# Last layer's self-attention: the values product as four one-head column tiles, with one bias eviction per token tile

## The diff under test

The values product of a step becomes four matmuls. Each has the 32 value columns of one head as weights and that head's 128 transposed probabilities as the moving side, and writes its own 32 partitions of the bank, at the 128 columns of the group `g`. After four groups one bank holds the whole 128x512 result of a token tile, and VectorE evicts it with one addition of the bias. The two result banks now alternate by token tile, not by step, and the output projection of tile `t` waits for the eviction of that tile alone.

```diff
             def values(i):
                 t, g = divmod(i, NG)
                 pe.wait_ge(s["p_T"], i + 1)
-                if i >= 2:
-                    pe.wait_ge(s["o_done"], i - 1)
-                pe.matmul(PB[:, 4 + i % 2, :], m.v[:, t, g * P:(g + 1) * P], m.pT[:, i % 2].rearrange("p h n -> p (h n)"),
-                          start=True, stop=True).then_inc(s["o_full"], 1)
+                if g == 0 and t >= 2:
+                    pe.wait_ge(s["o_done"], t - 1)
+                for h in range(4):
+                    last = pe.matmul(PB[h * DH:(h + 1) * DH, 4 + t % 2, g * P:(g + 1) * P],
+                                     m.v[:, t, g * P + h * DH:g * P + (h + 1) * DH], m.pT[:, i % 2, h, :], start=True, stop=True)
+                last.then_inc(s["o_full"], 1)
...
             pe.wait_ge(s["w_out_in"], 16)
-            pe.wait_ge(s["o_done"], n)
             for t in range(NT):
+                pe.wait_ge(s["o_done"], t + 1)
                 for k in range(KC):
...
-            def outputs(i):
-                t, g = divmod(i, NG)
-                dve.wait_ge(s["o_full"], i + 1)
-                for h in range(4):
-                    r = slice(h * DH, (h + 1) * DH)
-                    ins = dve.tensor_scalar(m.oT[r, g, t * P:(t + 1) * P], PB[r, 4 + i % 2, h * P:(h + 1) * P],
-                                            m.bq[r, 2, g:g + 1], None, ALU.add)
-                ins.then_inc(s["o_done"], 1)
+            def outputs(t):
+
+                dve.wait_ge(s["o_full"], NG * (t + 1))
+                dve.tensor_tensor(m.oT[:, :, t * P:(t + 1) * P], PB[:, 4 + t % 2, :].rearrange("p (g n) -> p g n", g=NG),
+                                  m.bq[:, 2, :].unsqueeze(2).to_broadcast([P, NG, P]), ALU.add).then_inc(s["o_done"], 1)
...
-                if i >= 3:
-                    outputs(i - 3)
+                if i >= 3 and (i - 2) % NG == 0:
+                    outputs((i - 3) // NG)
```

## The program it belongs to

```python
    def _L1_ffn_ref(src, in_proj_w, in_proj_b, out_w, out_b, gate_w, gate_b, w1, b1, w2, b2, ...):
        S, B, D, H, E, K, F = (512, 4, 512, 16, 8, 2, 2048)
        ...
        s_len, bsz, d = src.shape
        dh = d // H
        qkv = src @ in_proj_w.T + in_proj_b
        q, k, v = jnp.split(qkv, 3, axis=-1)
        ...
        scale = dh ** (-0.5)
        scores = jnp.einsum('sbhd,tbhd->bhst', q, k) * scale
        attn = jax.nn.softmax(scores, axis=-1)
        ctx = jnp.einsum('bhst,tbhd->sbhd', attn, v).reshape(s_len, bsz, d)
        attn_out = ctx @ out_w.T + out_b
        x = _ln(src + attn_out, ln1_g, ln1_b)
        tok = x.reshape(-1, d)
        logits = tok @ gate_w.T + gate_b
        ...
        for e in range(E):
            h = jax.nn.relu(tok @ w1[e].T + b1[e]) @ w2[e].T + b2[e]
            moe_out = moe_out + combine[:, e:e + 1] * h
```

## Where the time went without the edit

| | |
|---|---|
| time, median of 3 runs | 3035.74 us (3034.62 to 3041.35) |
| the profiled execution | 3042.59 us, span 3040.8 us |
| TensorE matmul busy | 2749.0 us (90%), mean granted clock 0.959 |
| VectorE busy | 1532.5 us (50%) |
| ScalarE busy | 1409.9 us (46%) |
| chain that ended last | TensorE 72%, VectorE 14%, issue 5%, ScalarE 5% |

### One profiled run, no edit

The page is one execution under the profiler, slowest core; times in us unless marked ns, Lnnn a source line. Parts: engine busy times, 40 slices in busy tenths (PEclk is TensorE's granted clock), DMA queues, the critical chain, the costliest instruction groups (busy, mean ns, idle before and its releaser), DMA issues.

```text
span 3040.8 us, 46155 instructions
## 1 busy us (share of the span) xinstructions
PE 2749.0 (90%) x18734; PEld 2067.4 (68%) x18734; DVE 1532.5 (50%) x2259; ACT 1409.9 (46%) x1949; POOL 311.2 (10%) x220
## 2 busy tenths in 40 slices
PE   7999999999997777999999999998977786699996
PEld 5787787777775465788887878885422233588885
DVE  4423423532435553253244235324699728488887
ACT  4545644654644231354344335432533224377774
POOL 1000000000000000000000000000088620200001
PEclk9999999999998898999999999999988999699998
DMA  3101101100002021210011011002000040499996
GB/s 147 45 1 45 45 1 44 45 23 23 15 1 106 34 80 60 84 45 33 13 45 45 1 44 45 1 15 90 28 0 0 0 161 3 176 353 358 352 356 206
DMA packets 72837, 240.67 MB, mean 79 GB/s; under 512 B 9624, under 2 KB 10264, under 8 KB 62528
## 3 DMA queue, kind: packets, MB, share of 16 engines
q1 hardware_dynamic: 71376, 233.78, 21.7%
q0 software_dynamic: 1280, 4.20, 0.4%
HBM read 225.83 MB, written 12.12 MB: 78 GB/s over the span
## 4 chain that ended last, share of the span: by engine, by line
PE 72%; DVE 14%; issue 5%; ACT 5%; DMA 2%; POOL 1%; DVEq 0%; SPq 0%; ACTq 0%; POOLq 0%
PE banks L496 19%; PE banks L484 15%; PE banks L504 5%; PE banks L2167 5%; PE banks L2191 5%; PE banks L539 5%; DVE banks L1688 4%; PE banks L864 2%; PE banks L554 2%; PE banks L1138 2%; DVE E_weighed L1697 1%; PE banks L442 1%; DVE A_ctx_lo L641 1%; PE banks L1181 1%; PE banks L1540 1%
## 5 line engine op out<-in xcount | busy, mean ns | idle before, releaser
L670 DVE TENSOR_REDUCE A_maxima<-A_probs 128x1 f32<-128x402 f32 (+1 forms) x192 | 128.5, 704 | 420.9 <-ACT A_probs L333 419.2
L668 DVE CUSTOM_DVE_ANT_0 D_probs<-banks,D_score_bias 128x402 f32<-128x402 f32 (+1 forms) x192 | 131.5, 713 | 384.3 <-PE banks L504 298.3
L2327 DVE TENSOR_TENSOR F_w_lo<-F_raw,F_w_hi 128x2048 fp32r<-128x2048 f32 x120 | 272.1, 2290 | 66.3 <-ACT F_w_hi L1989 64.7
L1989 ACT ACTIVATE F_w_hi<-F_raw 128x2048 fp32r<-128x2048 f32 x120 | 226.6, 1918 | 27.8 <-PE banks L2111 17.3
L1600 PE MATMUL banks<-E_weighed,ident 128*128 128x512 f32 x256 | 146.0, 724 | 66.4 <-POOL E_weighed L1450 52.1
L484 PE MATMUL banks<-A_ctx_hi,A_wk_hi 128*128 128x402 f32 x512 | 192.8, 377 | 1.2 <-DVE A_queriesT L700 1.2
L484 PE MATMUL banks<-D_ctx_hi,D_wk_hi 128*128 128x402 f32 x512 | 189.9, 371 | 0.0
L484 PE MATMUL banks<-A_ctx_hi,A_wk_lo 128*128 128x402 f32 x512 | 179.6, 351 | 0.0
L484 PE MATMUL banks<-A_ctx_lo,A_wk_hi 128*128 128x402 f32 x512 | 178.8, 349 | 0.0
L484 PE MATMUL banks<-D_ctx_hi,D_wk_lo 128*128 128x402 f32 x512 | 177.5, 347 | 0.0
L484 PE MATMUL banks<-D_ctx_lo,D_wk_hi 128*128 128x402 f32 x512 | 176.4, 345 | 0.0
(11 more groups left out here) (434 smaller groups left out, 6188.8 us busy)
## 6 DMA issues: line engine op xcount, KB each, us to landing
F_raw<-in_F_w_dram SPq DMA_DIRECT2D x120, 1024.0 KB, 5.8
A_ctx_raw<-in_ctx_dram SPq DMA_DIRECT2D x32, 804.0 KB, 4.4
D_ctx_raw<-in_ctx_dram SPq DMA_DIRECT2D x32, 804.0 KB, 4.4
C_w_raw<-in_C_w_qkv_dram SPq DMA_DIRECT2D x4, 1536.0 KB, 7.2
slot_rows_in<-F_tok SPq DMA_DIRECT2D x1, 3840.0 KB, 19.7
F_rows_in<-slot_rows_in SPq DMA_DIRECT2D x15, 256.0 KB, 5.3
slot_rows_out<-F_rows_out SPq DMA_DIRECT2D x14, 256.0 KB, 6.0
F_w_in<-in_F_w_in_dram SPq DMA_DIRECT2D x1, 3072.0 KB, 10.1
```

The costliest lines, as they stand in the source:

```text
L668: ins = dve.tensor_tensor_reduce(dst, src, side, 1.0, NEG, ALU.add, ALU.max, mx)
L670: ins = dve.tensor_reduce(mx, m.p[:, j, t0:t0 + n], AX.X, ALU.max)
L1989: act.activation(m.whi[j][:, n % 2, :], m.raw[j][:, n % 2, :], ACT.Copy).then_inc(s[f"w{j + 1}_hi"], 1)
L2327: dve.tensor_tensor(m.wlo[j][:, n % 2, :], m.raw[j][:, n % 2, :], m.whi[j][:, n % 2, :].bitcast(F32), ALU.subtract).then_inc(s[f"w{j + 1}_ ...
```

## Forecast, written ahead of the run

VectorE was taken to set the pace of the last layer's attention loop. Thirteen steps saving 1.25 us each (16 us) plus 2 us at the end gave about 18 us less: 3018 us, range 3011 to 3027.

## On the chip

Change in run time: -0.5%.

The changed kernel takes 3023.15 us (median of 5, 3019.94 to 3023.83) beside 3036.49 us (median of 5, 3034.62 to 3041.35) for the kernel before: 0.995 of the time, 95% interval 0.9932 to 0.9968, about 13 us less. The predicted time was 3018 us, in a range of 3011 to 3027.

A forecast was written before the change was run, and what follows sets the result against it.

The forecast's parts named there:

- VectorE's step falls from 3.60 to about 2.35 us, and the loop by 16 us: Last layer's attention loop: fewer evictions shorten each step from 3.60 to 2.35 us, saving 16 us over thirteen steps.
- The narrow tiles overlap: Values product on TensorE: matmuls on 32-column tiles overlap, eight records of 128 columns taking an estimated 0.26 us.
- The tail gives another 2 us: Loop's end: projection starts 2.4 us after the last product, not 4.6, its last eviction hidden: 2 us more.
- the rival: Granted clock falls to half, doubling TensorE's work per step and the projection's 14 us: about 3048 us; slower 0.02.
- The total: Whole kernel: about 18 us of the savings in loop and tail should reach the end.

## Afterwards

### Why the prediction was right on the loop and wrong on the tail

**What made the kernel faster.** The cause is the number of VectorE's evictions, not the shorter values product. Sixteen steps with four narrow evictions each (1.46 us a step) became four evictions of 128x512 (0.60 us per four steps), on the engine that set the pace of the loop. With the single eviction but the full-width product of before, which leaves out the separation of the heads, the kernel took 3019.74 us, 0.9939 of the kernel before (interval 0.9923 to 0.9956). With the column tiles but the narrow evictions of before it took 3041.38 us, 1.0013 (1.0003 to 1.0022). The tiles are what allows the single eviction, as they put each head's 32x128 result where it belongs and no unwanted blocks beside it.

**VectorE's step falls from 3.60 to about 2.35 us, and the loop by 16 us: right.** It measured 2.31 us a step, and the loop, from the first scores addition to the last normalising product, went from 53.82 to 37.26 us, 16.6 us less. VectorE filled its step in the trace of before, and both other engines waited for it, TensorE 1.22 us and ScalarE 1.46 us a step, so what was taken from VectorE could be had up to about those waits.

**The narrow tiles overlap: right, at a larger price than estimated.** The estimate was 0.26 us per step; the trace shows 0.35 us up to the scores behind them, and 0.59 us where it was 0.49 from the start of the transposes to that of the values (2519.37 to 2519.96 after, 2525.02 to 2525.51 before). Eight records of 128 columns are as many columns as the two records of 512 of the full-width product, which took 0.86 us (2525.51 to 2526.37 before). The gain did not hang on the overlap: with the full-width product and the single eviction the loop was only 1.29 us longer, 38.55 us.

The Trainium skill, "TensorEngine Tiling (Array Packing)", section "Key Properties", says that different tiles can run loads and matmuls in parallel and that a change of tiling mode drains the engine. The 0.35 us for eight records agree with the first; the 0.10 us more between transposes and values would fit the second, but no run here shows what they are.

**The tail gives another 2 us: wrong.** The prediction let the projection start some 2 us sooner and took its 14 us as given. It did start sooner, 2.45 us behind the end of the last product where it had been 4.65; the estimate was 2.4, but its closeness is partly luck, as the last transposes ran at half clock, and with the idle time filled it was 1.77. But the stretch from the last product to the last addition behind the projection measured 19.15 us, against 19.35: 0.2 us gained. The step that failed is the clock: the prediction had named its fall as the rival, with a small chance and for the whole stretch, and a short fall came. The granted clock went from 1.00 to 0.50 at about 2542 us, in the second of TensorE's idle stretches of 1.72 and 0.80 us at the end of the loop, and back at about 2549, and the projection took 15.98 us in place of 13.97: some 4 us of it at half clock. In the one trace with three more matmuls in those idle stretches the clock held and the tail was 16.50 us; with the full-width product and the single eviction it held too, though idle stretches of 1.21 and 0.30 us remained, and the tail was 16.98 us. So the 2 us were there to be had, and the clock took them.

**Why the clock fell there.** This stays open. It fell at the end of the loop in all three traces with narrow tiles and unfilled idle time: in the changed kernel and in the one with a single wait ahead of the projection after an idle stretch of 1.72 us, and with the tiles and the narrow evictions in one of 2.59 us. It held there in the three others, the kernel before among them, whose idle stretches were 2.08 and 0.77 us and then 1.94 us ahead of the projection:

```profile
2557.40 0.66 PE L2087 MATMUL banks<-ident,F_probs 128*128 128x128 f32 x4 [2.08 <-DVE F_probs L2266]
2559.68 0.66 PE L2087 MATMUL banks<-ident,F_probs 128*128 128x128 f32 x4 [0.77 <-DVE F_probs L2266]
```

That would fit idle time and narrow tiles together, but the narrow product also leaves TensorE less work, 0.35 us a step in place of 0.86, and no run separates the two. And the start of the loop shows that the same code can go either way. There all six kernels run the same full-width matmuls behind the same idle stretch of 2.41 us. The clock fell to 0.50 in two traces, of the kernel before and of the changed kernel with the filled idle time, and held in the four others. The first transposes of the loop show it, in the kernel before, the filled one and the changed one:

```profile
2509.21 0.99 PE L2087 MATMUL banks<-ident,F_probs 128*128 128x128 f32 x4 [2.41 <-DVE F_probs L2266]
2506.97 0.96 PE L2087 MATMUL banks<-ident,F_probs 128*128 128x128 f32 x4 [2.41 <-DVE F_probs L2273]
2508.47 0.66 PE L2087 MATMUL banks<-ident,F_probs 128*128 128x128 f32 x4 [2.41 <-DVE F_probs L2268]
```

So one trace of each kernel shows what a fall costs, but neither what brings it nor that the added matmuls kept it away.

**The wait per projection tile.** With one wait for all evictions ahead of the projection, in place of one per tile, the projection waited 0.91 us and the tail was 19.61 us, 0.46 us longer: a small part of the gain.

**The total.** The traces show 16.8 us less between the first scores addition and the last addition behind the projection. About 0.8 us of it is the fall at the start of the loop of before: with the tiles and the narrow evictions, at the same 3.60 us a step and without that fall, the loop took 53.05 us in place of 53.82. The forecast was 18 us. The medians show 13.3 us, and their interval, 0.32 to 0.68% or 10 to 21 us, holds both; what makes up the rest of the distance is not shown. What the fall at the end of the loop costs the whole kernel is open too: where the filled idle time saved 2.65 us in the tail, the loop took 0.81 us more and gating 2.36 us more, at a lower mean clock (0.54 against 0.58), and the one run took 3022.48 us.

### What to carry to other kernels

Look for the engine that the others wait for in the steady step, and count its instructions: four evictions of 32 partitions cost it 1.46 us where one of all 128 partitions costs 0.60, for a quarter as many wanted elements. Matmuls that write each head straight to its place, so that one wide eviction can follow, pay by what they take off the eviction, even when TensorE itself has time to spare. Ahead of a long run of matmuls look at the granted clock as well: a fall there can take back what an earlier start gives, as it took back 2 us here.

### What the runs showed of the hardware that was not expected

A narrow eviction of 32x128 took 0.35 us and one of 128x512, with sixteen times the elements, 0.69 us, from the same banks. The first is a `tensor_scalar`, the second a `tensor_tensor` instruction.

At the end of the loop the granted clock fell with narrow tiles and idle stretches of 1.72 and 0.80 us, but not with full-width matmuls and idle stretches of 2.08, 0.77 and 1.94 us. At its start, behind 2.41 us of idle time and with the same full-width code, it fell to 0.50 in two of six traces. Neither the length of one idle stretch nor the code next to it tells whether the clock holds.

The gating behind the projection, the same code in all six kernels, took 52.6 to 52.8 us in three traces (before the change, after it, and with the full-width product and the single eviction) and 55.1 to 55.2 us in the other three, at mean granted clocks of 0.56 to 0.58 and of 0.54.
